# Cross attention of a two-layer decoder: where the softmax denominators are summed and applied

## The diff under test

VectorE sums the exponentials of each row and head along the 77 columns and inverts the 128x8 sums; GpSimd multiplies the exponentials in SBUF by them, one step behind the subtraction; the transposes wait for that. The matmuls with ones and VectorE's inversion and multiplication of 128x256 go; ScalarE copies the value product from PSUM. The pipeline is deeper (transposes at g-3, values at g-4, output at g-8), with five buffers of scores in place of four and four of `x` in place of three.

```diff
     NT = NC * TJ
-    LT, LV, LO = 2, 3, 6
+    LT, LV, LO = 3, 4, 8
+    SR = 5
     W4 = 4 * SK
-    XR = 3
+    XR = 4
     scale = 1.0 / float(np.sqrt(HD))
...
         qT = st.sb("qT", [P, 2, KD, CH])
-        s_sb = st.sb("s", [P, 4, HB, SK])
+        s_sb = st.sb("s", [P, SR, HB, SK])
         mx = st.sb("mx", [P, 2, HB])
-        rec = st.sb("rec", [P, 2, 2 * P])
+        den = st.sb("den", [P, 2, HB])
+        rec = st.sb("rec", [P, 2, HB])
         pT = st.sb("pT", [SK, 2, HB, P])
...
             pool.memset(kblk[:, :, :, :], 0.0).then_inc(zeroed, 1)
-            pool.memset(ones[:, :], 1.0).then_inc(zeroed, 1)
             pool.wait_ge(half_set, 1)
...
             rstd(1)
-            for g in range(G):
-                if not gated:
+            for g in range(G + 1):
+                if g:
+                    s3 = s_sb[:, (g - 1) % SR]
+                    pool.wait_ge(rec_done, g)
+                    pool.tensor_tensor(s3, s3, rec[:, (g - 1) % 2].unsqueeze(2).to_broadcast([P, HB, SK]), ALU.mult).then_inc(mul_done, 1)
+                if not gated and g < G:
+                    s3 = s_sb[:, g % SR]
                     pool.wait_ge(max_done, g + 1)
-                    s3 = s_sb[:, g % 4]
                     pool.tensor_tensor(s3, s3, mx[:, g % 2].unsqueeze(2).to_broadcast([P, HB, SK]), ALU.subtract).then_inc(sub_done, 1)
...
                 dve.wait_ge(s_mm, g + 1)
-                if g >= 4:
-                    dve.wait_ge(p_mm, g - 3)
-                s3 = s_sb[:, g % 4]
+                if g >= SR:
+                    dve.wait_ge(p_mm, g - SR + 1)
+                s3 = s_sb[:, g % SR]
                 raw = ps[:, 0:2, 0:W4].rearrange("p m (h s) -> p m h s", h=4)
...
-            def evict(v):
-                T, half = v // 2, v % 2
-                dve.wait_ge(pv_mm, v + 1)
-                if v >= 2:
-                    dve.wait_ge(o_done, v - 1)
-                dve.reciprocal(rec[:, half], ps[:, 4, 2 * P:]).then_inc(rec_done, 1)
-                dve.wait_ge(rec_done, v + 1)
-                if half == 0 and T >= 2:
-                    dve.wait_ge(o_mm, T - 1)
-                dve.tensor_tensor(oT[:, T % 2, 2 * half:2 * half + 2, :].rearrange("p k t -> p (k t)"), ps[:, 4, 0:2 * P], rec[:, half],
-                                  ALU.mult).then_inc(o_done, 1)
+            def total(g):
+                dve.wait_ge(exp_done, g + 1)
+                if g >= 2:
+                    dve.wait_ge(rec_done, g - 1)
+                dve.tensor_reduce(den[:, g % 2], s_sb[:, g % SR], AX.X, ALU.add).then_inc(den_done, 1)
+                dve.wait_ge(den_done, g + 1)
+                if g >= 2:
+                    dve.wait_ge(mul_done, g - 1)
+                dve.reciprocal(rec[:, g % 2], den[:, g % 2]).then_inc(rec_done, 1)
...
                     add_rows((g - 1 - LO) // 2)
+                if 1 <= g <= G:
+                    total(g - 1)
                 if g < G:
...
                         normalise(c + 1, u)
-                if 0 <= g - LV < G:
-                    evict(g - LV)
                 if g < G and u == U - 1:
...
                 keep_q(0, m)
-            for g in range(G + LT):
+            for g in range(G + LV):
                 v = g - LT
...
                             keep(c, t)
+                v = g - LV
+                if 0 <= v < G:
+                    T, half = v // 2, v % 2
+                    act.wait_ge(pv_mm, v + 1)
+                    if half == 0 and T >= 2:
+                        act.wait_ge(o_mm, T - 1)
+                    act.activation(oT[:, T % 2, 2 * half:2 * half + 2, :].rearrange("p k t -> p (k t)"), ps[:, 4, 0:2 * P], ACT.Copy).then_inc(o_done, 1)
                 if g < G:
                     act.wait_ge(sub_done, g + 1)
-                    act.activation(s_sb[:, g % 4], s_sb[:, g % 4], ACT.Exp).then_inc(exp_done, 1)
+                    act.activation(s_sb[:, g % SR], s_sb[:, g % SR], ACT.Exp).then_inc(exp_done, 1)
                 for c in range(1, NC):
...
             def turn_p(v):
-                pe.wait_ge(exp_done, v + 1)
+                pe.wait_ge(mul_done, v + 1)
                 if v:
...
                 for h in range(HB):
-                    i = pe.transpose(ps[0:SK, 2 + h // 4, (h % 4) * P:(h % 4 + 1) * P], s_sb[:, v % 4, h, :], ident[:, :])
+                    i = pe.transpose(ps[0:SK, 2 + h // 4, (h % 4) * P:(h % 4 + 1) * P], s_sb[:, v % SR, h, :], ident[:, :])
                 i.then_inc(p_mm, 1)
...
                     pe.wait_ge(o_done, v)
-                for part_of in range(2):
-                    for k in range(2):
-                        at = (2 * part_of + k) * P
-                        for h in range(4):
-                            head = half * HB + 4 * k + h
-                            w = ones[:, :] if part_of else v_s[:, b, head * HD:(head + 1) * HD]
-                            i = pe.matmul(ps[h * HD:(h + 1) * HD, 4, at:at + P], w, pT[:, v % 2, h // 2 * 4 + 2 * k + h % 2, :], start=True, stop=True)
+                for k in range(2):
+                    for h in range(4):
+                        head = half * HB + 4 * k + h
+                        i = pe.matmul(ps[h * HD:(h + 1) * HD, 4, k * P:(k + 1) * P], v_s[:, b, head * HD:(head + 1) * HD], pT[:, v % 2, h // 2 * 4 + 2 * k + h % 2, :], start=True, stop=True)
                 i.then_inc(pv_mm, 1)
```

More of the change, by code:

```diff
@@ L651, in stage_cross @@
         v_s = st.sb("v", [SK, B, D])
-        ones = st.sb("ones", [SK, HD])
         bias = st.sb("bias", [P, 3, KD])
@@ L698, in stage_cross @@
         pv_mm = st.sem("pv_mm")
+        den_done = st.sem("den_done")
         rec_done = st.sem("rec_done")
+        mul_done = st.sem("mul_done")
         o_done = st.sem("o_done")
@@ L757, in _ @@
             load_x(2)
+            load_x(3)
             for c in range(NC):
@@ L765, in _ @@
                 sp.dma_start(chunk_rows(x_out, c), y[:, c % 2]).then_inc(stored[c % 2], 16)
-                if c + 3 < NC:
-                    load_x(c + 3)
+                if c + XR < NC:
+                    load_x(c + XR)
             for p in range(2):
@@ L916, in keep_q @@
                 i.then_inc(q_done, 1)
-            act.wait_ge(zeroed, 2)
+            act.wait_ge(zeroed, 1)
             if biased:
@@ L1051, in _ @@
             pe.wait_ge(k_set, KD)
-            pe.wait_ge(zeroed, 2)
+            pe.wait_ge(zeroed, 1)
             for g in range(G + LO + 1):
```

## The program it belongs to

```python
def _L0_xattn_ref(hidden_states_query, hidden_states_key, attention_mask, Wq, bq, Wk, bk, Wv, bv):
    ...
    scores = jnp.einsum('bhqd,bhkd->bhqk', q * scale, k)
    scores = scores + ((1.0 - attention_mask) * -10000.0)[:, None, :, :]
    probs = jax.nn.softmax(scores, axis=-1)
    ctx = jnp.einsum('bhqk,bhkd->bhqd', probs, v)
    ...
# the second one: no biases, a causal mask, and an output projection
def _L1_xattn_ref(query, key, value, Wq, Wk, Wv, Wo):
    ...
    attn = jax.nn.softmax(scores, axis=-1)
    attn = jnp.nan_to_num(attn, nan=0.0)
    out = jnp.einsum('bhqk,bhkd->bhqd', attn, V)
    out = out.transpose(0, 2, 1, 3).reshape(B, Sq, E)
    return out @ Wo.T
```

## The kernel as it stood

| what | value |
|---|---|
| median of the timed runs | 5792.49 us |
| the profiled execution's own time / its span | 5796.42 us / 5794.6 us |
| granted TensorE clock, mean | 0.958 |
| `xa`, 806 to 1137 us: PE busy / DVE busy / ACT busy / POOL busy | 305.77 / 270.71 / 140.45 / 90.67 us of 331, clock 1.00 |
| multiply of the value product, `oT<-ps,rec` L860 | 425 ns each, 64 in each stage |
| `xa` L843, reduction of 128x616 from SBUF to 128x8 | 795 ns each |
| `xa` L1017, matmuls with ones: records, duration each | 1024, 273 ns |
| from the first score matmul to the last row tile, `xa` / `xb` | 806 to 1153 us / 3195 to 3620 us |

### Its profile

How to read it: one execution, slowest core, us unless ns; L and a number is a source line. 1 busy time by engine, 2 the same in 40 slices (tenths; PEclk the granted TensorE clock), 3 DMA queues, 4 the chain that set the end, 5 groups by cost and what they waited for, 6 DMA issues and landing times. The chain is left out here.

```text
span 5794.6 us, 79758 instructions
## 1 busy us (share of the span) xinstructions
PE 5352.0 (92%) x27984; PEld 2680.2 (46%) x27984; DVE 2768.6 (48%) x4211; ACT 1657.0 (29%) x2162; POOL 1113.8 (19%) x792
## 2 busy tenths in 40 slices
PE   8999979889999899799978999559999999999999
PEld 4444446544445444344434555424444444444444
DVE  3252248754443222254532676645545455455554
ACT  1010024322111100234321332124444444444443
POOL 1010012211112100000001000333333333333333
PEclk9999999989999999899989999579999999999999
DMA  1010021131011222699975000469588745845546
GB/s 54 8 51 0 15 70 60 39 90 39 17 29 59 100 94 87 170 208 206 207 195 192 30 30 30 151 222 341 188 320 284 244 148 157 294 152 197 181 131 233
DMA packets 437269, 771.20 MB, mean 133 GB/s; under 512 B 64386, under 2 KB 207238, under 8 KB 436564
## 3 DMA queue, kind: packets, MB, share of 16 engines
q1 hardware_dynamic: 375892, 724.24, 38.3%
q0 software_dynamic: 34304, 44.13, 3.9%
q10 hardware_dynamic: 26880, 0.19, 0.3%
HBM read 576.17 MB, written 116.79 MB: 120 GB/s over the span
## 5 line engine op out<-in xcount | busy, mean ns | idle before, releaser
L2630 PE MATMUL ex_ps<-ex_w,ex_xT 128*64 128x512 f32 x5376 | 1230.3, 600 | 20.8 <-DVE ex_w L2514 20.6
L2514 DVE COPY ex_w<-ex_shelf 128x4096 f32 x336 | 769.9, 2292 | 527.1 <-PE ex_ps L2630 388.1
L2565 ACT ACTIVATE ex_w<-ex_shelf 128x4096 f32 x168 | 607.8, 3618 | 1047.0 <-PE ex_ps L2646 1019.2
L2630 PEld LDWEIGHTS ex_ps<-ex_w,ex_xT 128*64 128x64 f32 x5376 | 373.7, 138 | 659.7 <-issue 611.4
L2646 PE MATMUL ex_ps<-ex_w,ex_hT 128*64 128x256 f32 x5376 | 611.9, 380 | 5.8 <-ACT ex_hT L2581 3.8
L2646 PEld LDWEIGHTS ex_ps<-ex_w,ex_hT 128*64 128x64 f32 x5376 | 390.1, 137 | 271.4 <-issue 101.4
L2484 POOL DMA_INDIRECT out<-ex_y,ex_ix_out x168 | 286.2, 1704 | 1186.0 <-DVE ex_ix L2502 828.2
L2467 POOL DMA_INDIRECT ex_x<-moe_xn,ex_ix x168 | 411.2, 2447 | 96.2 <-issue 51.3
L1391 PE MATMUL ff_ps<-ff_w,ff_hT 128*128 128x512 f32 x768 | 349.6, 598 | 0.8 <-DVE ff_w L1273 0.8
L1548 PE MATMUL pr_ps<-pr_w,pr_xT 128*128 128x512 f32 x768 | 336.7, 595 | 5.5 <-DMA pr_bias<-L_attn_bq 5.5
L1346 ACT ACTIVATE ff_gT<-ff_ps,ff_bet,ff_gam 128x128 f32<-128x128 f32 x384 | 143.9, 459 | 457.6 <-PE ff_ps L1399 457.6
(11 more groups left out here) (274 smaller groups left out, 7069.7 us busy)
## 6 DMA issues: line engine op xcount, KB each, us to landing
ex_shelf<-L_ffn_w SPq DMA_DIRECT2D x128, 2048.0 KB, 16.5
ex_shelf<-L_ffn_wo SPq DMA_DIRECT2D x64, 2048.0 KB, 12.0
cv_gt<-cv_g SPq DMA_DIRECT2D x320, 128.0 KB, 3.2
cv_vt<-cv_v SPq DMA_DIRECT2D x256, 128.0 KB, 4.2
ff_x<-x SPq DMA_DIRECT2D x16, 1024.0 KB, 7.9
at_low<-x SPq DMA_DIRECT2D x8, 1024.0 KB
x<-at_acc SPq DMA_DIRECT2D x8, 1024.0 KB, 4.2
xa_x<-x SPq DMA_DIRECT2D x8, 1024.0 KB, 8.9
```

Source lines behind the costliest of these rows:

```text
L2514: dve.tensor_copy(w_s[n][:, :], pick(shelf[n], buf)).then_inc(w_set[n].sem, 1)
L2565: act.activation(w_s[2][:, :], pick(shelf[2], buf), ACT.Copy).then_inc(w_set[2].sem, 1)
L2630: mm = pe.matmul(ps[q * G:(q + 1) * G, which, 0:FQ], xT[:, p % 2, k, :], wu[which][:, k, q * FQ:(q + 1) * FQ], start=k == 0, stop=k == KD - 1)
```

## On the chip

The kernel needs nearly the same time, 0.14% less.

The changed kernel takes 5784.99 us (median of 17 executions, 5776.85 to 5795.38) against 5792.86 us for the kernel before in the same series: ratio 0.9986, 95% interval [0.9979, 0.9992]. That is 8 us faster, where 32 us were forecast.

What follows compares the result with a forecast made beforehand. The prediction took TensorE to bound `xb` and, in `xa`, VectorE's work or ring, with TensorE setting the pace only around projections. It summed 31 + 5 - 4 = 32 us faster, 5760 us, range 5745 to 5787 us.

Steps and rivals of the forecast that it cites:

- The first stage gains 5 us: In `xa`, only steps around the two projections gain 0.55 us each, 12 us in all at best; 5 us taken.
- the ring of 4.75 us: In an `xa` step: mask, maximum, GpSimd's subtraction, exponential, reduction and inversion, and gaps, closing within one step in 4.75 us.
- the 4.3 to 4.8 us that VectorE needs per step: In `xa` before the change: VectorE's need in a step without projection, so those steps gain nothing.
- In the second stage TensorE is the bound: In `xb`, TensorE is busy 385.6 of 392 us, so nearly all of 35 us comes back; 31 us taken.
- chain of 3.5 us: In `xb`: VectorE's maximum, subtraction, ScalarE's exponential, reduction and inversion, and gaps take 3.5 us, under a step's 6 us.
- The group of ones is worth 0.55 us per step: In `xb`, removing the matmuls with ones frees TensorE for 0.55 us per step, 35 us over 64 steps.
- The drain costs 4 us: At the output, the pipeline is two steps deeper; its drain costs about 2 us in each stage, 4 us together.
- The way to the other side: In `xa`, GpSimd's passes stretch to 2 us, costing 83 us, ending near 5840 us; chance of slower 0.08.

## Review

### Why the prediction was right in direction and wrong in size

The forecast was 32 us faster, 5760 us, from three terms: 31 us in the second cross attention (`xb`), 5 us in the first (`xa`), less 4 us for the drain of the deeper pipeline. Measured: 5784.99 against 5792.86 us, ratio 0.9986 [0.9979, 0.9992]. The median lies just inside the upper end of the range of 5745 to 5787 us, but the gain, 0.14%, is a quarter of the forecast one; a change of less than 0.2% had been given a chance of 0.12. That the time still fell in the range is partly luck: the two stages together gained 2.8 us, and some 5 us more lie in parts of the kernel that the change does not touch.

The main cause of the small gain is an order. VectorE sums the exponentials of step g-1 before it takes the scores of step g, so mask, maximum, GpSimd's subtraction, ScalarE's exponential, sum and inversion follow one another within each step, and the next step's mask waits for all of it. With the order of scores and sum swapped on VectorE, and of subtraction and scaling on GpSimd, and with no work taken away, the kernel took 5704.48 us, 80 us less than the changed kernel (ratio to before 0.9843 [0.9827, 0.9860]): `xa` went from 341.6 to 287.5 us and `xb` from 385.9 to 367.0.

Stage lengths here run from a stage's first score matmul to its last; TensorE's work in a stage is that length less its listed waits. Step by step:

- *The first stage gains 5 us: steps without a query projection keep their length, since the ring of 4.75 us is close to the 4.3 to 4.8 us that VectorE needs per step today.* This step failed: `xa` took 12.7 us more. Already the forecast's own terms, 0.80 + 0.80 + 1.76 + 0.42 us and 0.5 to 0.7 of the rest, come to 4.3 to 4.5 us, less than the ring. The ring was sized well (4.65 to 4.9 us in the trace, mask addition to mask addition; the inversion, taken at 0.1 us, is 0.20). But before the change such steps took 4.12 to 4.79 us in the six middle chunks, 4.46 us on average against 4.80 after; mostly 3.66 and 4.26 us in the last chunk, which carries no projection; and some 2 us in the first three steps, while the pipeline fills. The forecast had one length for all of them. From the first mask addition to the last, `xa` grew by 14.0 us: 6.0 in the first eight steps, 4.0 in the 48 steps of the middle chunks, 4.0 in the last seven.
- *The lower clock was not in the sum at all.* In TensorE's terms the 12.7 us of `xa` are 19.3 us more waits (24.1 to 43.4 us) and 23 us more for the same matmuls at a lower clock, against 30 us of work less (328.9 - 24.1 = 304.8 us before, 275.0 with the order swapped at clock 1.00, 298.2 after at 0.91). Of the 30 us, 24.7 are the ones; some 2.6 of the rest are, by an estimate from the starts of such groups, work of two steps that the deeper pipeline now does behind the last scores, and what is left was not traced. Behind a wait of 1.79 us eight transposes took 1.99 in place of 1.10 us, and the granted clock over `xa` was 0.91 where it had been 1.00. The Trainium skill, "TensorE: Matmul & The Clock Gate", section "What's actually happening", says that the gate follows how busy TensorE has recently been, with two states, 1.2 and 2.4 GHz; the trace agrees, with durations near a factor of two apart and the clock back at 1.00 once the waits were cut from 43.4 to 12.5 us.
- *In the second stage TensorE is the bound, its chain of 3.5 us on VectorE fits under 6 us, and 31 us come back.* The bound was named rightly, but 15.5 us came back, because the chain did not fit in every step. TensorE's work fell by 30.3 us (390.5 to 360.2), and its waits rose by 14.8 us (10.9 to 25.7). The chain was compared with the mean step, but steps differ: the one that follows an output projection held under 3 us of TensorE's work (3422.86 - 3418.96 us less a wait of 1.07), and there the chain started late as well. ScalarE's copy waited some 3.2 us for the output projection of the same step, and the exponential, the sum and the next scores stood behind it. A third buffer for the copied product alone brought 7.3 us of `xb` back, the swapped order 18.9, both together no more than the order alone.
- *The group of ones is worth 0.55 us per step.* That was its time from its start to the start of the next group; part of that is the handover to the next group, which stays when the value product comes last. Both groups took 3402.91 - 3401.90 = 1.01 us before and the one that is left 3404.22 - 3403.65 = 0.57 us after: 0.44 us. Put back into the kernel with the swapped order, the ones were 24.7 us of work in `xb`, 0.41 us for each of the 60 groups between the first and the last scores. That TensorE's work in `xb` fell by nearly the forecast 31 us all the same is luck: the other 5.6 us are mostly two steps' work, an output projection of 3.70 us among it, that moved behind the last scores and was not saved.
- *The drain costs 4 us.* From the last score matmul to the last residual addition, start to start, it was 18.9 us before and 19.5 after in `xa`, 23.6 and 23.5 in `xb`: 0.5 us in all. That the missing ones make up for it is shown only in part: put back into the kernel with the swapped order, they made the drain longer by 0.1 us in `xa` and by 1.3 in `xb`.
- *The way to the other side was a ring stretched by GpSimd's second pass, to 5840 us.* The ring was the right place, and the size was not. All 64 scaling passes in `xa` took 1.22 us. Of the 64 subtractions 36 took 1.22 us and 28, the ones that met VectorE's normalisation, 1.45 us, and so it was in the kernel before too. The Trainium skill, "Perfetto Trace Analysis", section "Optimizing Scalar/DVE Operations", says that GpSimd and VectorE share a read port of SBUF; the 1.45 against 1.22 us agree with it for the normalisation, while the scaling passes beside VectorE's mask addition and maximum show no such cost.

What the removal of the ones is worth depends on the order: put back into the changed kernel, they cost 3.4 us in `xa` and 18.5 in `xb`; with the ring cut, 18.1 and 23.8. Left out of the kernel before alone (with VectorE inverting the value product in their place), they brought 10.6 and 25.2 us, so in `xa` the changed kernel did worse than this part of it by itself.

Left open: the two stages together are only about 3 us shorter, while the whole is 8 us shorter. The remaining 5 us lie in stages that the change does not touch, whose length differs by as much between executions (from the last row tile of `xb` to the end: 2174, 2167, 2164, 2165, 2168, 2164 and 2174 us in seven kernels that compute the same there). How much of the swapped order's gain comes from VectorE's half and how much from GpSimd's was not tried. An estimate from the durations above: swapped on GpSimd alone, VectorE's ring would stay as it is; swapped on VectorE alone, a ring through GpSimd's scaling would be left, 1.22 + 1.22 to 1.45 + 0.72 + 0.80 + 0.20 = 4.2 to 4.4 us and gaps, so both halves may be needed.

### What to carry to other kernels

When a reduction over a result is moved onto the engine that also makes that result's input, look at where it stands in that engine's order: ahead of the next step's input it closes a ring through every engine in between, and the ring's length, not any engine's busy time, becomes the period. Compare the ring with the period seen in the timeline, start to start of one line, and not with a sum of rounded parts. When stages of a pipeline are moved apart, check every reuse of a small buffer: a wait that pointed a step back may now point into the same step, and all that stands behind it in that engine's order is late as well.

### What the runs showed of the hardware

Short repeated gaps were enough to lose clock: in the changed kernel's first cross attention, with TensorE's waits at 43.4 of 341.6 us, none over 3.0 us, the granted clock was 0.91 and the matmul work took 23 us longer than in the kernel that differs in order alone; in the kernel before without the ones, with waits of 36.8 of 318.3 us but none over 1.2 us, it was 0.99, and so it was in the second stage of the changed kernel, with waits of 25.7 of 385.9 us, the longest 2.8 us. Extra matmuls whose result nobody reads cost 3.4 us in the stage with the clock of 0.91, instead of 24.7 us of work: they filled 10.5 us of waits, and the clock rose to 0.95. An inversion of 128x8 from SBUF takes 0.20 us on VectorE, against 1.75 us for 128x256 from PSUM.
